# The next batch's input turned and copied ahead of pair 4's output

## The edit

In iterations that have both a batch ahead and a late batch, TensorE turns `xn_T` in pair 6 before it turns pair 4's output, and ScalarE reads it (`attention_input`) before `copy_out(b, 4)`. In iterations without a late batch the order stays.

```diff
@@ slot_b (TensorE)
-                elif p == 6 and turn.front is not None:
+                elif p == 6 and turn.front is not None and turn.late is None:
                     turn_rows(turn, "xn_T", "ln1", turn.front)
@@ iteration (TensorE)
                     slot_of_passes(turn, p)
+                    if p == 6 and turn.front is not None and turn.late is not None:
+                        turn_rows(turn, "xn_T", "ln1", turn.front)
                     if p >= 2:
                         turn_out(b, p - 2)
                     slot_b(turn, p)
@@ iteration (ScalarE)
                     if p + 2 < NP:
                         exp_k(b, p + 2)
+                    if p == 6 and a is not None and late:
+                        attention_input(turn)
                     if p >= 2:
                         copy_out(b, p - 2)
                     if p == 5 and late:
                         copy_from_mx(turn, "ffn2_T", uT)
-                    if p == 6 and a is not None:
+                    if p == 6 and a is not None and not late:
                         attention_input(turn)
```

## The program it belongs to

```python
x = x + 0.5 * einsum('bsi,oi->bso', layernorm(x), sign(ffn_weight))
y = layernorm(x)                    # input of the attention block
h = layernorm(y) * ln1_g + ln1_b    # "xn" in the kernel
Q, K = phi(h @ Wq), phi(h @ Wk)     # phi = elu + 1; 16 heads of 64
V = h @ Wv
num = causal sum over keys of (Q . K) V;  den = max(causal sum of Q . K, 1e-6)
y = y + (num / den) @ Wo
y = y + gelu(layernorm2(y) @ Wf1) @ Wf2
x = x + y
x = x + 0.5 * einsum('bsi,oi->bso', layernorm(x), sign(ffn_weight))
```

## The kernel as it stood

| | before |
|---|---|
| time, median of 3 runs | 523.59 us (523.34 to 523.87) |
| profiled execution | 523.05 us |
| its span in the profile | 521.3 us |
| TensorE matmul (PE) busy | 501.8 us (96%) |
| TensorE weight load (PEld) busy | 418.0 us (80%) |
| VectorE (DVE) busy | 393.8 us (76%) |
| ScalarE (ACT) busy | 328.0 us (63%) |
| GpSimd (POOL) busy | 157.3 us (30%) |
| chain that ended last | PE 74%, ACT 13%, DVE 7%, issue 3% |

### One profiled run, no edit

How to read it: one execution, slowest core, us unless ns; L and a number is a source line. 1 busy time by engine, 2 the same in 40 slices (tenths; PEclk the granted TensorE clock), 3 DMA queues, 4 the chain that set the end, 5 groups by cost and what they waited for, 6 DMA issues and landing times.

```text
span 521.3 us, 19242 instructions
## 1 busy us (share of the span) xinstructions
PE 501.8 (96%) x8294; PEld 418.0 (80%) x8294; DVE 393.8 (76%) x1041; ACT 328.0 (63%) x655; POOL 157.3 (30%) x177
## 2 busy tenths in 40 slices
PE   5989899999999999999999999999999999999996
PEld 4668777878888878888888888888888887788876
DVE  5769787787688876897778986788768885678754
ACT  4657666667556676567656775567755667567452
POOL 5014321243033430533305322143403342033322
PEclk9989999999999999999999999999999999999999
DMA  7000000000000000001000010000100000000001
GB/s 227 21 3 23 3 2 23 3 3 3 2 23 3 13 12 17 9 3 23 1 21 3 3 23 1 23 3 4 23 1 3 3 19 5 3 3 3 23 1 40
DMA packets 11906, 8.10 MB, mean 16 GB/s; under 512 B 1456, under 2 KB 11312, under 8 KB 11824
## 3 DMA queue, kind: packets, MB, share of 16 engines
q1 hardware_dynamic: 10992, 6.49, 4.6%
q10 hardware_dynamic: 832, 0.39, 0.3%
HBM read 4.79 MB, written 2.10 MB: 13 GB/s over the span
## 4 chain that ended last, share of the span: by engine, by line
PE 74%; ACT 13%; DVE 7%; issue 3%; POOL 1%; DMA 0%; DVEq 0%; ACTq 0%
PE pr_k L515 8%; PE pr_q L515 7%; PE scs L664 7%; PE avs L701 5%; PE pr_k L628 5%; PE avs L682 5%; PE mx L498 4%; PE ks L645 4%; PE mx L467 3%; PE ks L621 3%; PE mx L452 3%; PE mx L468 3%; PE mx L469 2%; PE scs L515 2%; PE avs L515 2%
## 5 line engine op out<-in xcount | busy, mean ns | idle before, releaser
L372 POOL TENSOR_TENSOR oT_lo<-oT,oT_hi 128x512 fp32r<-128x512 f32 x63 | 81.0, 1286 | 153.9 <-ACT oT L1010 153.9
L1182 DVE TENSOR_TENSOR probs<-scs,causal 128x1024 f32<-128x1024 f32 x64 | 78.1, 1220 | 10.4 <-PE scs L664 9.7
L1167 DVE SCALAR_TENSOR_TENSOR kT<-e_k,r_k 128x512 f32<-128x512 f32 x64 | 44.1, 690 | 27.3 <-ACT r_k L978 27.2
L1167 DVE SCALAR_TENSOR_TENSOR qT<-e_q,r_q 128x512 f32<-128x512 f32 x64 | 44.6, 697 | 23.9 <-ACT r_q L985 23.5
L984 ACT ACTIVATE e_q<-pr_q 128x512 f32<-128x512 f32 x64 | 38.3, 599 | 35.0 <-PE pr_q L515 35.0
L664 PE MATMUL scs<-qT,kT 64*64 64x128 f32 (+1 forms) x2048 | 54.8, 245 | 0.0
L996 ACT ACTIVATE k_rows<-pr_k 128x384 f32<-128x384 f32 x64 | 31.4, 491 | 31.1 <-PE pr_k L628 31.1
L664 PEld LDWEIGHTS scs<-qT,kT 64*64 64x64 f32 x2048 | 48.9, 134 | 1.5 <-issue 1.5
L1195 DVE SCALAR_TENSOR_TENSOR o_rows<-rden,avs 128x256 f32<-128x256 f32 x128 | 48.1, 417 | 2.2
L977 ACT ACTIVATE e_k<-pr_k 128x512 f32<-128x512 f32 x64 | 38.6, 603 | 17.0 <-PE pr_k L515 16.9
L701 PE MATMUL avs<-v_aug,probs 128*64 128x65 f32 x1024 | 43.9, 228 | 0.0
(11 more groups left out here) (239 smaller groups left out, 1239.9 us busy)
## 6 DMA issues: line engine op xcount, KB each, us to landing
x_in<-in_L_attn_x SPq DMA_DIRECT2D x15, 64.0 KB, 2.4
x_in<-in_L_attn_x SPq DMA_DIRECT2D x7, 128.0 KB, 2.1
out<-x SPq DMA_DIRECT2D x7, 128.0 KB, 1.9
out<-x SPq DMA_DIRECT2D x14, 64.0 KB, 2.1
w_raw<-in_L_attn_Wv SPq DMA_DIRECT2D x1, 512.0 KB, 4.2
w_raw<-in_L_attn_Wk SPq DMA_DIRECT2D x1, 512.0 KB, 4.9
w_raw<-in_L_attn_Wq SPq DMA_DIRECT2D x1, 512.0 KB, 5.8
wo_raw<-in_L_attn_Wo SPq DMA_DIRECT2D x1, 512.0 KB, 6.6
```

Source lines behind the costliest of these rows:

```text
L372: pool.tensor_tensor(oT_lo[:, p, :], oT[:, p % 2, :], oT_hi[:, p, :].bitcast(F32), ALU.subtract) \
L1167: dve.scalar_tensor_tensor(to[:, p % 3, :], e[:], 1.0, r[:], ALU.min, ALU.add).then_inc(phi_set, 1)
L1182: dve.tensor_tensor(probs[:, p % 2, :, :, :].rearrange("p e (n m) t -> p (e n) (m t)", m=2), scs[:].rearrange("p e (n m) -> p (e n) m", n= ...
```

## Measured

The kernel needs nearly the same time, 0.2% less.

The changed kernel takes 522.27 us (median of 19 runs) against 523.51 us of the kernel before (19 runs): ratio 0.998, 95% interval 0.9973 to 0.9987, so 0.7 to 1.4 us less. Like with like, the medians differ by 0.74 and 0.78 us.

What follows compares the result with a forecast made beforehand. TensorE runs almost without a gap in pairs 6 and 7, so only its weight-load stops for ScalarE can be won: 0.18 plus 0.08 is 0.26 us per iteration, 1.3 us in five, giving 522.3 us, likely 521.6 to 523.2.

Steps and rivals of the forecast that it cites:

- The sign product's wait: Pair 7's last sign product waits 0.27 us for ScalarE to read the shared bank; 0.18 us counted as won.
- The key-row wait: Turn of pair 4's output waits 0.32 us for ScalarE's copy of pair 7's key rows; 0.08 us counted as won.
- the room before the mask: In pair 6, the mask ends at 364.27 us, ahead of the scores that need it, leaving room.
- The way to be slower: Pair 4's later copies hold up the turn of pair 5's output by 0.25 us; about 524.8 us; chance of slower 0.06.

## Afterwards

### Why the prediction was right, and which step of it missed

The forecast was 522.3 us (521.6 to 523.2), and 522.27 us was measured. The main cause of the gain is the one it named: in iterations 2 to 6 the last sign product on TensorE waited for ScalarE, which copied pair 4's output before it read the shared bank of the next batch's input. With the input read first, the time from pair 7's key-value products to the sign product fell from 0.650 to 0.450 us. With ScalarE's order alone changed this 0.200 us came out in full at the sign product, 0.120 us of it was left at the end of the stretch of pairs 6 and 7, and the kernel took 0.999 of the time before (0.9982 to 0.9999). TensorE's new order won nothing alone, and added 0.091 us an iteration on top of ScalarE's.

- **The sign product's wait.** The forecast counted 0.18 of the 0.27 us of idle weight load. It was 0.200 us in each of five iterations. Right, and close in size.
- **The key-row wait.** The forecast counted 0.08 of 0.32 us for placing the input's turns behind the query projection, while ScalarE copies pair 7's key rows. It was 0.094 us. What the forecast did not say is that this part depends on the other one: with TensorE's order alone changed, the 94 ns were won and lost again within the stretch, since the sign product then waited 0.37 instead of 0.27 us; the ratio was 0.9999 (0.9989 to 1.0009).
- **The step that missed: the room before the mask.** The forecast held that VectorE's mask of pair 6, ending at 364.27 us in iteration 5, left room ahead of the scores on TensorE. But the first keys of pair 6 (the first products of the masked scores with the values) stand ahead of the next scores and read the masked tile themselves, and their weights had started at 364.44, 0.17 us after the mask. The stop taken out lies between pair 5's all-keys products, on which VectorE's normalisation ahead of the mask waits, and these first keys, so TensorE came nearer to the mask by the 0.200 us won at the sign product. The distance from the mask's end to the first keys' weights shrank only from 0.17 to 0.05 us, by 0.12 us; the other 0.08 us (0.083 us from stretch to stretch) was handed back in each iteration. When half of the normalisation before that mask was left out, the first keys waited no more, and the stretch from pair 7's key turns to the next batch's projection, 8.284 us before and 8.073 us after the change, took 7.989 us.
- **The sum.** The forecast had 0.26 us per iteration, 1.3 us in five. The traces give 0.200 + 0.094 - 0.083 = 0.211 us, 1.05 us in five, inside the measured 0.7 to 1.4 us. The gross gain of 0.294 us was 0.034 us more than forecast, and the 0.083 us that went back to the mask were not in the sum, so the forecast is 0.05 us an iteration too high, 0.25 us in five.
- **The luck in it.** That forecast and median agree to 0.03 us is chance. The forecast subtracted too large a gain from a median of three runs (523.59 us; 523.51 us over 19). Of the measured distance of 1.24 us, the traces explain 1.05 us, and runs at a like granted clock differ by 0.74 and 0.78 us.
- **The way to be slower** did not come: pair 4's copies, pushed back, end at 362.98 us in iteration 5, and the turn of pair 5's output needs them only at 363.61.

What a weight load's idle time is worth differs from place to place: 0.32 us of it gave back 0.094 us behind the query projection, 0.27 us gave back 0.200 us behind the key-value products. The Trainium skill says in "TensorE: Matmul & The Clock Gate", under Step-by-step, that TensorE pulls weight loads ahead of matmuls in flight while the matmuls stay in order. The trace before agrees: in iteration 5 the weight loads for the turn of pair 5's output began at 363.46 us, while the sign product's matmuls ran until 363.73. The projection's last matmul, 0.39 us long, ran through most of the first gap, while the key-value products start only some 0.04 us apart (12 in 0.52 us) and ended halfway through the second. This fits which of the two gaps gave back more; that it is the reason, and why these sizes, was not tested.

The busy time of TensorE shows none of this. In the stretch of 8.28 us of iteration 5 before, and in the 8.20 us after (with 0.13 us more than usual in the scores, once), the windows read, in us busy, PE, PEld, DVE, ACT, POOL, then the granted clock:

```profile
357.84:366.12 8.28, 8.15 (x218) 7.11 (x214) 6.63 (x19) 5.51 (x12) 3.09 (x3) 1.00 0.02 5
```

```profile
358.29:366.49 8.20, 8.20 (x218) 7.40 (x214) 6.64 (x19) 5.44 (x12) 3.31 (x3) 1.00 0.02 5
```

PE was busy for 98% of the stretch before, and 0.21 us came out of it nevertheless. The Trainium skill says in "Perfetto Trace Analysis", under Identifying the Most-Contended Engine, that TensorE's matmul busy share is no good measure of how close a kernel is to roofline, and that the busy share of the weight loads serves better. This trace agrees: the weight loads were busy for 86% of the stretch before and 90% after, so their row showed room where PE's did not.

### What to carry to other kernels

Where an engine off the bottleneck releases two buffers one after the other, look up which of them the bottleneck engine asks for first, and release them in that order; here this alone was worth 0.200 us each time at the stop itself and 0.120 us at the end of the stretch, and the later release held up nobody, since after the change that buffer was asked for 0.63 us after it was ready. A stop taken out moves everything behind it nearer to the next producer: look at the room before every wait that follows, up to the first consumer of that producer, and subtract what exceeds it. Take a small difference from stretches that repeat in the trace rather than from two spans.

### What the runs showed that was not expected

- The stretch repeats to within 2 ns over five iterations, and yet the start of the kernel varies: pair 7's key turns of iteration 2 began at 172.66 us before and at 173.68 us after, at 172.15, 172.60 and 172.38 us in the three experiments, a spread of 1.53 us against the gain of 1.05 us. Two parts of it can be read in the traces. Iteration 0's first scores already began at 22.92 to 23.88 us. And TensorE's granted clock was 0.50 (1.2 of 2.4 GHz) for 3.41 us from 27.3 us on before, 28.2 us after and 27.4 us with ScalarE's order alone, just behind a stop of 1.80 us that TensorE made for VectorE's keys; in the two other traces the clock stayed at 1.00 there, behind a stop of the same length. A projection's matmul took 0.63 us in that time instead of 0.40 us. Why the clock fell in some executions and not in others stays open.
- In iteration 5 of the profile after, pair 6's earlier chunks to all-keys products took 1.628 us instead of 1.497 us, once, at a granted clock of 1.00. No other iteration of the five traces shows this, and its cause stays open.
